# A relational graph layer on one core: blocks of 119 nodes instead of 118, the last block finished inside the loop, clears and conversions on other engines

**Trace summary.** How to read it: one execution, slowest core, us unless ns; L and a number is a source line. 1 busy time by engine, 2 the same in 40 slices (tenths; PEclk the granted TensorE clock), 3 DMA queues, 4 the chain that set the end, 5 groups by cost and what they waited for, 6 DMA issues and landing times.

```text
span 1028.1 us, 24569 instructions
## 1 busy us (share of the span) xinstructions
PE 766.2 (75%) x4265; PEld 605.9 (59%) x4265; DVE 741.5 (72%) x2323; ACT 515.4 (50%) x1181; POOL 753.7 (73%) x809
## 2 busy tenths in 40 slices
PE   0275877787777877878778778788787687787885
PEld 0164765575666655756556656566565565666665
DVE  8796999778777667667666676676666766765767
ACT  5784565454554544545445445444454454544530
POOL 7677677777777777777777777777777777777770
PEclk9997888778788788787876877867878878777676
DMA  9596122222222222222222222222222222222220
GB/s 268 160 207 127 51 60 57 58 59 58 56 61 57 59 55 58 58 57 58 56 57 57 57 56 60 55 59 55 58 58 57 58 58 57 57 57 56 58 54 13
DMA packets 54308, 71.31 MB, mean 69 GB/s; under 512 B 15214, under 2 KB 39550, under 8 KB 54222
## 3 DMA queue, kind: packets, MB, share of 16 engines
q0 software_dynamic: 25248, 51.76, 20.0%
q1 hardware_dynamic: 28974, 18.69, 7.1%
HBM read 63.99 MB, written 6.40 MB: 68 GB/s over the span
## 4 chain that ended last, share of the span: by engine, by line
POOL 37%; issue 36%; PE 8%; DVE 7%; DMA 5%; SPq 2%; POOLq 0%; DVEq 0%; ACT 0%; ACTq 0%
POOL hg L558 37%; PE acc L1620 4%; DMA hg<-h_table,idx 4%; SPq L439 2%; PE fin L1653 2%; DVE onehot L1108 1%; DVE ring L1122 1%; DVE x_all L1250 1%; PE acc L1624 1%; DMA x_all<-in_x 1%; DVE fin L1202 1%; PE acc L1627 1%; DVE blk L1208 0%; PE zp L1642 0%; POOLq L566 0%
## 5 line engine op out<-in xcount | busy, mean ns | idle before, releaser
L558 POOL DMA_INDIRECT hg<-h_table,idx x729 | 692.3, 950 | 225.0 <-issue 216.2
L1620 PE MATMUL acc<-onehot,hg 128*128 128x104 f32 (+2 forms) x1578 | 473.9, 405 | 198.4 <-DMA hg<-h_table,idx 154.0
L1620 PEld LDWEIGHTS acc<-onehot,hg 128*128 128x128 f32 x1578 | 310.7, 245 | 303.7 <-issue 186.3
L1108 DVE TENSOR_SCALAR onehot<-iota,key_f 128x104 f32<-128x104 f32 (+2 forms) x789 | 238.4, 326 | 33.0 <-DVE ring L1122 15.1
L670 ACT ACTIVATE idx<-src_i 128x3 int32 (+1 forms) x243 | 49.7, 205 | 338.0 <-PE acc L1627 336.7
L1624 PE MATMUL acc<-onehot,ones_bf 128*128 128x104 bf16 (+2 forms) x789 | 217.4, 275 | 0.0
L1122 DVE TENSOR_TENSOR ring<-ring,acc 128x512 f32 x263 | 178.7, 679 | 10.3 <-PE acc L1627 8.6
L1653 PE MATMUL fin<-w_sb,blk 128*118 128x128 f32 x848 | 158.4, 336 | 5.8 <-DVE blk L1419 5.8
L1250 DVE SCALAR_TENSOR_TENSOR x_all<-fin,inv,x_all 118x128 f32 (+1 forms) x400 | 137.3, 343 | 18.7 <-PE fin L1653 17.9
L690 ACT ACTIVATE loophot<-loop_far,ones 96x256 bf16<-96x256 f32 x263 | 133.6, 508 | 31.2
L1653 PEld LDWEIGHTS fin<-w_sb,blk 128*118 128x118 f32 x848 | 143.8, 241 | 7.7 <-DVE blk L1419 6.8
(11 more groups left out here) (165 smaller groups left out, 453.8 us busy)
## 6 DMA issues: line engine op xcount, KB each, us to landing
hg<-h_table SPq DMA_DIRECT2D x1523, 0.5 KB
hg<-h_table,idx POOLq DMA_INDIRECT x729
out<-x_all SPq DMA_DIRECT2D x52, 59.0 KB
x_all<-in_x SPq DMA_DIRECT2D x7, 384.0 KB, 6.0
h_table<-h_all SPq DMA_DIRECT2D x7, 384.0 KB
h_all<-h_table SPq DMA_DIRECT2D x5, 504.0 KB
x_all<-in_x SPq DMA_DIRECT2D x5, 504.0 KB
late_src<-in_src SPq DMA_DIRECT2D x47, 0.1 KB
```

The source lines that it names most:

```text
L558: nc.gpsimd.indirect_dma_start(out=hg[:, j, :], out_offset=None, in_=table, in_offset=bass.IndirectOffsetOnAxis(ap=idx[:, j:j + 1], axis=0 ...
L1108: nc.vector.tensor_scalar(onehot[:, t, 0:(e - a) * R].rearrange("p (r n) -> p r n", r=R), by_node[:, :, a:e], key_f[:, bass.ds(i * IT + t, ...
L1620: nc.tensor.matmul(both[:, 0, :, a:e], hg[:, slot, :], hot.rearrange("p (r n) -> p r n", r=R), start=(j == 0), stop=(j == n - 1), skip_gro ...
```

**Timings so far.**

| | before |
|---|---|
| time, median of 3 runs | 1028.61 us (1028.58 to 1028.99) |
| the profiled execution: its own time, span | 1029.8 us, 1028.1 us |
| busy PE / DVE / ACT / POOL | 75% / 72% / 50% / 73% |
| last gather issued (GpSimd ends) | 1002.12 us of the span |
| last group summed and added to the ring | 1012.2 us |
| out stores in the page | 52, the median one 59.0 KB |

**Computes.**

```python
h = jnp.maximum(_layernorm(x, axis=-1), 0.0)
# _L0_gnn_ref(h, W, W_root, bias, edge_index, edge_type):
x_j = h[src]
out = h @ W_root + bias
for r in range(8):
    m = (edge_type == r).astype(x.dtype)
    msg = x_j @ W[r] * m[:, None]
    agg = jax.ops.segment_sum(msg, dst, num_segments=n)
    cnt = jax.ops.segment_sum(m, dst, num_segments=n)
    out = out + agg / jnp.maximum(cnt, 1.0)[:, None]
x = x + out
```

**Change tried.**

- BLK goes from 118 to 119. There are still 53 blocks; the last holds 62 nodes instead of 114, and all rows of its edges are among those fetched singly.
- LATE_AT goes from (20, 31, 42, 51) to (20, 31, 42, 47); SyncE fetches a second chunk of 32 rows before every eighth block. Block 52 is then made, multiplied, summed and stored within iterations 48 to 50 and the start of the tail; iteration 51 joins what is left of late_ring (48 nodes) to the ring.
- The block of 49 is made and multiplied in iteration 51 by the code of the tail. `end()` finishes 49 (its 8 additions), 50 and 51; 50 and 51 go to two different buffers (spare_blk, blk).
- In the first stage the ring's clears, five memsets on VectorE, become one memset of 200 columns on VectorE and two times two copies of zeros on ScalarE (columns 200 to 476 behind the normalization, 476 to 627 in iteration 1). The conversions of the destination and source lists to float go from ScalarE (steps 2 and 6) to VectorE (in step 3 and behind the last step).
- The sum of the checks (badT, flag) is taken in iteration 16 instead of in the end part.

```diff
-BLK = 118
+BLK = 119
-TAILB = range(BLOCKS - LAG - 1, BLOCKS)
+LASTB = BLOCKS - 1
+TAILB = range(LASTB - LAG - 1, BLOCKS)
-LATE_FROM = (BLOCKS - 1) * BLK + 4
+LATE_SPREAD = 20
+LATE_FROM = start_of(MAIN) * N // E - LATE_SPREAD
+LAST_AT = LASTB * BLK - LATE_FROM
-LATE_AT = (20, 31, 42, 51)
+LATE_AT = (20, 31, 42, ENDI - 5)
+LAST_MADE, LAST_LOW, LAST_HIGH, LATE_JOINED = range(ENDI - 4, ENDI)
+WRITTEN = LATE_AT + (LAST_MADE, LAST_LOW, LAST_HIGH, LATE_JOINED)
-ZERO_CUTS = [0, 3200, 4800, 6400, 8000, 2 * R * (SPAN + WINN)]
+ZERO_CUTS = (0, 200, LIVE * BLK, SPAN + WINN)
...
 # SyncE
-            for b in range(BLOCKS):
-                if b < chunks_of_late:
-                    fetch_rows(b)
-                store(b, BLK if b < BLOCKS - 1 else LASTN)
+            fetched = 0
+            for b in range(LASTB):
+                for _ in range(2 if b % FETCH_MORE == FETCH_MORE - 1 else 1):
+                    if fetched < chunks_of_late:
+                        fetch_rows(fetched)
+                        fetched += 1
+                if b == ENDB:
+                    sp.wait_ge(late_step, TERM_STEPS + R + 1)
+                    sp.dma_start(out[LASTB * BLK:N, :], x_all[0:LASTN, LASTB, :]).then_inc(stored, 16)
+                store(b, BLK)
...
 # ScalarE, first stage
-                if k == 2:
-                    act.wait_ge(edges_in[1], 96)
-                    nc.scalar.activation(e_rows[:, 1, :, :], e_rows_i[:, 1, :, :], ACT.Copy).then_inc(dst_conv, 1)
-                if k == 6:
-                    act.wait_ge(edges_in[0], 96)
-                    nc.scalar.activation(e_rows[:, 0, :, 0:RAW], e_rows_i[:, 0, :, 0:RAW], ACT.Identity,
-                                         bias=minus_hole[0:RC, :]).then_inc(src_conv, 1)
...
+            def clear_columns(step):
+                at = slice(ZERO_CUTS[step], ZERO_CUTS[step + 1])
+                for a in range(2):
+                    nc.scalar.activation(ring[:, a, :, at], zeros[:, 0:at.stop - at.start].unsqueeze(1)
+                                         .to_broadcast([P, R, at.stop - at.start]), ACT.Copy).then_inc(ring_cleared, 1)
+
+            act.wait_ge(fills_made, 1)
+            clear_columns(1)
             act.wait_ge(src0_i, 1)
...
+                    if static(i, 1) and q == 3:
+                        clear_columns(2)
...
 # VectorE, first stage
-            clear_ring(0)
+            nc.vector.memset(ring[:, :, :, ZERO_CUTS[0]:ZERO_CUTS[1]], 0.0).then_inc(ring_cleared, 1)
...
-                if 1 <= k < ZERO_STEPS:
-                    clear_ring(k)
+                if k == 3:
+                    dve.wait_ge(edges_in[1], 96)
+                    nc.vector.tensor_copy(e_rows[:, 1, :, :], e_rows_i[:, 1, :, :]).then_inc(dst_conv, 1)
...
             scales(NORM_STEPS - 1)
+            dve.wait_ge(edges_in[0], 96)
+            nc.vector.tensor_scalar(e_rows[:, 0, :, 0:RAW], e_rows_i[:, 0, :, 0:RAW], -HOLE, None,
+                                    ALU.add).then_inc(src_conv, 1)
...
 # VectorE, block 52
+            def make_late_block(i):
...
+                nc.vector.scalar_tensor_tensor(out=last_own, in0=late_ring[:, 1, :, part], scalar=LOOP_FLAG / 2, in1=h_b,
+                                               op0=ALU.is_ge, op1=ALU.mult).then_inc(late_step, 1)
+                dve.wait_ge(late_step, LATE_GROUPS + 1)
+                nc.vector.tensor_tensor(last_blk, late_ring[:, 0, :, part], last_own, ALU.add).then_inc(late_step, 1)
...
+            def add_late_terms(half):
...
+                for r in range(half * (R // 2), (half + 1) * (R // 2)):
...
+                        nc.vector.scalar_tensor_tensor(out=to, in0=z, scalar=by, in1=to,
+                                                       op0=ALU.mult, op1=ALU.add).then_inc(late_step, 1)
...
                     if q == 1 and b is not None:
                         finish_sums(b, i * GROUPS)
-                    if q == 3 and b is not None:
+                    if q == 3 and static(b, ENDB):
+                        last_inverses(0)
+                        make_last_block(0)
+                    elif q == 3 and b is not None:
                         make_block(b)
...
+                    if static(i, LAST_MADE) and q == 1:
+                        make_late_block(i)
+                    if static(i, LAST_MADE) and q == 3:
+                        late_inverses()
+                    if static(i, LAST_LOW) and q == 3:
+                        add_late_terms(0)
+                    if static(i, LAST_HIGH) and q == 3:
+                        add_late_terms(1)
+                    if static(i, LATE_JOINED) and q == 0:
+                        join_late()
...
 # VectorE, end()
-                b0, b1, b2 = TAILB
                 at = places_of(ENDI)
-                onehots(ENDI, 0, GT, inverse_counts(b0 - 1))
+                onehots(ENDI, 0, GT, [])
+                add_last_terms(0)
+                dve.wait_ge(late_step, TERM_STEPS + R + 2)
                 add_group(ENDG - 2, 3, at[0])
-                join_late()
-                onehots(ENDI, 1, GT, add_terms(b0 - 1, range(0, 3)))
+                onehots(ENDI, 1, GT, [])
                 add_group(ENDG - 1, 4, at[1])
-                finish_sums(b0, ENDG)
-                in_turn(add_terms(b0 - 1, range(3, ADDS)))
-                make_last_block(b0)
+                finish_sums(TAILB[1], ENDG)
+                make_last_block(1)
                 onehots(ENDI, 2, GT, [])
-                dve.wait_ge(late_added, LATE_GROUPS + 1)
-                add_group(ENDG, 0, at[2], 2 * b0)
-                last_inverses(0, b0, 1)
-                add_last_terms(b0)
-                dve.wait_ge(tail_mm, 3)
-                nc.vector.tensor_scalar(flag[:, :], badT, 1.0, None, ALU.min).then_inc(flag_ready, 1)
+                last_inverses(1)
+                add_group(ENDG, 0, at[2])
+                add_last_terms(1)
                 add_group(ENDG + 1, 1, at[3])
                 add_group(ENDG + 2, 2, at[4])
-                finish_sums(b1, GMAIN)
-                finish_sums(b2, GMAIN)
-                make_last_block(b1)
-                last_inverses(1, b1, 2)
-                add_last_terms(b1)
-                make_last_block(b2)
-                add_last_terms(b2)
+                finish_sums(TAILB[2], GMAIN)
+                make_last_block(2)
+                last_inverses(2)
+                add_last_terms(2)
...
 # TensorE, iteration
+                    if static(i, LAST_MADE) and q == 2:
+                        late_counts()
...
+                    if static(i, LAST_LOW) and q == 2:
+                        late_relations(0, i)
...
+                    if static(i, LAST_HIGH) and q == 2:
+                        late_relations(1, i)
...
+                    if static(b, ENDB) and q == 3:
+                        last_relations(0, 0)
+                    if static(b, ENDB) and q == 4:
+                        last_relations(0, 1)
...
 # TensorE, end()
-                b0, b1, b2 = TAILB
-                relations(b0 - 1, R // 2 - 1, R // 2, z_low)
-                root_of(b0 - 1)
-                relations(b0 - 1, R // 2, R, z_high)
                 sums_of(ENDI, 0, GT)
-                tail_counts(0, b0, 1)
-                last_relations(b0)
+                tail_counts(1)
+                last_relations(1, 0)
+                last_relations(1, 1)
                 sums_of(ENDI, 1, GT)
-                pe.wait_ge(bad_ready, 1)
-                pe.wait_ge(group_added, ENDG)
-                nc.tensor.matmul(badT, bad1[:, :], ones[:, 0:1], start=True, stop=True).then_inc(tail_mm, 1)
                 sums_of(ENDI, 2, GT)
-                tail_counts(1, b1, 2)
-                last_relations(b1)
-                last_relations(b2)
+                tail_counts(2)
+                last_relations(2, 0)
+                last_relations(2, 1)
```

More of the change, by code:

```diff
@@ L360, in run_iterations @@
             before_loop()
-            for first, last in zip((STATICS,) + tuple(at + 1 for at in LATE_AT[:-1]), LATE_AT):
-                with eng.Fori(first, last) as i:
-                    iteration(i)
+            for first, last in zip((STATICS,) + tuple(at + 1 for at in WRITTEN[:-1]), WRITTEN):
+                if first < last:
+                    with eng.Fori(first, last) as i:
+                        iteration(i)
                 iteration(last)
@@ L760, in iteration @@
                     loop_onehot(g + 1, (q + 1) % GROUPS, part_wait)
-                    if b is not None:
+                    if b is not None and not static(b, ENDB):
                         if q == 1:
@@ new lines, in late_inverses @@
+            def late_inverses():
+                k = LASTB - ENDB
+                dve.wait_ge(late_mm, LATE_GROUPS + 1)
+                nc.vector.tensor_scalar(tail_unflag[0:LASTN, k, :], last_cntT, LOOP_FLAG / 2, 1.0 - LOOP_FLAG, ALU.is_ge,
+                                        ALU.mult).then_inc(late_step, 1)
```

(107 more changed lines are left out.)

89 lines of the change are left out of this document (51 added, 38 removed).

**Outcome.** Change in run time: -1.4%.

| | before | after |
|---|---|---|
| time, median of 6 runs | 1028.53 us (1027.61 to 1028.99) | 1013.26 us (1013.06 to 1014.82) |
| the profiled execution: its own time, span | 1029.8 us, 1028.1 us | 1012.33 us, 1010.6 us |
| last gather ends (GpSimd) | 1002.12 us | 995.29 us |
| from there to the end of the span | 25.98 us | 15.31 us |

The ratio is 0.9856 (95% interval 0.9843 to 0.9868): 15.3 us faster. The profiled execution of after is the fastest of its eight and that of before lies above its median, so the two traces differ by 17.5 us, 2.2 us more than the medians. In the traces 6.8 us went ahead of the last gather and 10.7 us behind it.

A forecast was written before the change was run, and what follows sets the result against it. GpSimd's back-to-back gathers were taken to pace the kernel, with work behind the last gather paid in full. 1028.6 - 6.8 (tail) - 2.0 (ahead of block 50) - 2.2 (start) = 1017.6 us, range 1014 to 1021.5 us.

The forecast's parts named there:

- GpSimd paces the loop, and the written-out iterations with block 52 cost nothing.: Iterations 48 to 50: block 52's some 6 us of VectorE and 4 us of TensorE fit idle time, counted 0.
- The feared other side: Iterations 47 to 51: tight VectorE-TensorE chaining stalls GpSimd 3 to 4 us in four iterations, giving 1031.6 us; slower: 3%.
- Block 52 leaves the end: 6.8 us.: Tail behind the last gather: VectorE's unoverlapped finish of the last block goes entirely, about -6.8 us.
- Ahead of block 50, the join, the root addition and a wait go: 2.0 us.: VectorE ahead of block 50: about 0.7, 0.3 and up to 1.6 us go; counted -2.0 us.
- The 0.7 us counted for the join: VectorE between block 49's additions and block 50: removing the join was said to save about 0.7 us.
- The remark that TensorE is near its limit there: Ahead of block 50: TensorE being near its limit was given with the count of -2.0 us.
- The start is worth 2.2 us.: First stage: VectorE some 3.8 us ahead at first words, h rows stored some 2 us earlier; counted -2.2 us.
- the normalized rows (h) that GpSimd's gathers need were said to come 2 us earlier: First stage: ScalarE loses two conversions, so last h rows are stored some 2 us earlier, against GpSimd's 3.02 us wait.
- ScalarE's new clear was said to eat half of VectorE's lead: Before the first words: ScalarE's first clear, 2 x 2208 elements, takes 5 us and eats half of VectorE's gain.

**Why the prediction was right in its direction and too small.**

The main cause of the gain is work taken from behind the last gather. GpSimd's gathers set the pace until about 1000 us, and what the other engines do behind them is paid in full. The change took that part from 26.0 to 15.3 us in the traces; with the first stage put back as it was and the rest of the change kept, the kernel takes 1018.3 us beside 1027.9 us of the kernel before, 9.6 us of the 15.3 (10.3 us by the ratio). Most of that is block 52, the last 62 nodes: finished at the end again, behind everything else, it makes the changed kernel 9.3 us slower. The start gave 4.5 us by the ratios, with 1.6 to 7.6 us as the widest bounds. These are waits of GpSimd in the first 110 us, and they hang on the clears of the ring of segment sums: with only the clears back on VectorE the changed kernel takes 1017.7 instead of 1013.3 us.

Predicted were 1017.6 us, with 1014 to 1021.5 as the range; measured were 1013.3 us, just below it. The mechanism, less work behind the last gather and fewer early waits, was right. What failed is the size of two terms, the start first of all: 2.2 us were counted, 4.5 measured.

- **"GpSimd paces the loop, and the written-out iterations with block 52 cost nothing."** Right. TensorE waits 3.98 us in each of the iterations 49 and 50 for the block's additions, and no gather of the changed kernel behind the first waits longer than 0.32 us. The feared other side, 3 to 4 us for GpSimd in each of those iterations, did not come at all.
- **"Block 52 leaves the end: 6.8 us."** Right in kind. In the traces it took 6.8 us from the end of block 51 to its own last addition, and nothing of that is at the end now. Put back there in its new form it costs 9.3 us, so the gain could not be had by the smaller last block alone. The two figures are for two forms of the block: in the new one its two halves of products wait for each other.
- **"Ahead of block 50, the join, the root addition and a wait go: 2.0 us."** Too small, and in part a wrong sum. The measured 9.6 to 10.3 us less 6.8 leave 2.8 to 3.5 us for it, if block 52 is worth its 6.8. The step left out a part of the diff: the fourth group of singly fetched rows left iteration 51, where TensorE had waited 3.84 us for it and for the block before it. That part alone, given to the kernel before, is worth 1.2 us (0.7 to 2.6 us by the interval). The 0.7 us counted for the join fit no join: the join took 1.98 us at 994.33 us, ahead of VectorE's wait for TensorE, and the 0.69 us at 1000.01 us are the fold of the ring's overlap, which the changed kernel still does. The remark that TensorE is near its limit there was the right lead: it was busy for 13.17 us without a gap, at a granted clock of 0.51. That 6.8 + 2.0 + 1.2 = 10.0 us comes near the measured tail is therefore no proof of the 2.0.
- **"The start is worth 2.2 us."** This was the larger miss: 4.5 us by the times (1.6 to 7.6 us at the widest, which alone would not exclude 2.2) and 5.6 us by the traces at the 100th gather. Three steps of it failed. First, the normalized rows (h) that GpSimd's gathers need were said to come 2 us earlier, by ScalarE's two conversions. They came 5.8 us earlier: besides the 2.0 us of the conversions, 3.8 us of ScalarE's waits for VectorE's statistics are gone, which VectorE had computed behind its memsets. With the memsets back on VectorE the last row came at 36.01 instead of 30.51 us. More of ScalarE's gain came from the work that VectorE lost than from its own. Second, ScalarE's new clear was said to eat half of VectorE's lead; it took 3.97 us in a gap of 4.89 us, and the first words (the sorted edges as integers, which ScalarE writes next) came 6.0 us earlier. VectorE also paid less than counted for the two conversions, 0.62 and 0.71 us instead of about 1.06 us each. Third, a wait of GpSimd of 3.02 us at 106 us, for an index copy, was not in the sum. It seems to hang on the loads of x by blocks: before, VectorE waited for them until 92.35 us at block 0 and TensorE stood 8.26 us behind it; in the changed kernel that wait ends at 83.49 us. No run changed these loads alone.
- **Which part of the start it was.** The clears. With only the conversions back on ScalarE the kernel takes 1014.4 us, 1.3 us more by the ratios, which the spread doesn't tell from nothing. The prediction had taken the earlier rows from the conversions alone.

Whether the 3.02 us wait at 106 us always comes to its full size is open: three kernels with the old first stage had 3.02, 2.54 and 0.56 us there. In the one with 0.56 us the 100th gather began 1.7 us earlier than in the kernel before, and the last one still ended 0.2 us later, so a gain seen at 137 us of one trace need not last to its end.

**What to carry to other kernels.**

When one engine paces the loop, count the time from its last instruction to the end, and take whole units of work out of that stretch; a unit whose inputs don't pass through the pacing engine (here the nodes whose rows are fetched singly) can be finished inside the loop, here without a longer wait for any gather, as long as the waits it makes (3.98 us here) stay shorter than the lead of the pacing engine. Before pricing such a step, name each instruction of the stretch by its line: here the fold was taken for the join, and the group that left iteration 51 had no price. In a start-up chain of several engines, follow a removed instruction to the engine that waits for its successor: the rows of waits name it, and a large part of the gain can be there, as here the 3.8 us of waits on ScalarE when VectorE lost its memsets. And put a new filler into a gap that the trace shows, as the clears of 3.97 us went into a wait of 4.89 us.

**What the runs showed of the hardware.**

- The same conversion of integers to float, 126 partitions by 938 elements, took 0.97 us on ScalarE and 0.62 us on VectorE (931 elements with an addition: 1.06 and 0.71 us). The timeline of VectorE of after has both:

```profile
13.02 0.62 DVE L1053 CAST e_rows<-e_space 126x938 f32<-126x938 int32 x1
...
26.89 0.71 DVE L1062 TENSOR_SCALAR e_rows<-e_space 126x931 f32<-126x931 int32 x1
```

  The Trainium skill ("Trainium Architecture — The Big Picture", "The five engines, in one table") calls VectorE up to about 3 times faster per element than ScalarE in simple arithmetic. The trace agrees in the direction, with 1.5 to 1.6 times here.
- Clears cost nearly the same on either engine: a memset of 1600 elements took 1.39 us on VectorE in the kernel before, 0.87 ns each, and two copies of 2208 took 3.97 us on ScalarE in the changed kernel, 0.90 ns each. The Trainium skill ("VectorE: DVE Perf Modes", "Zero memsets can be issued as uint32 (trn2)") gives a memset one cycle per element whatever the type; with the clock of 0.96 GHz that the table named above gives VectorE this is, as an estimate, 1.04 ns. The measurement, 0.87 ns, is below it and decides.
- The granted TensorE clock was 0.50, the lower of its two levels, while block 52 was finished alone, in the kernel before from 1019.05 us to the end as well as in the kernel with the block behind. It was also 0.50 to 0.51 behind a wait of TensorE of 3.5 us or more: 13.17 us long in the kernel before (from 989.03 us, behind 3.84 us) and 4.17 us in the changed one (from 983.83 us, behind 3.54 us). Eight passes of products of 119 nodes took 2.06 us at 983.83 us, at 0.50, and 1.10 us at 988.01 us, at 0.95. Shorter waits had it too: with the fourth group of rows moved alone, TensorE worked at 0.53 from 990.77 to 1001.20 us, behind a wait of 0.72 us.
